# Two attentions in one kernel: exponentials turned in head pairs, scores by quadrant, division after the value products

## The diff under test

Both attentions: the exponentials are turned undivided, 64 keys of two heads in one 128x128 block, so 8 turns a tile instead of 16; `bd` is gone. In c: scores are computed by quadrants of 64 rows and 64 columns with a masked key of 4 heads; values are stored in pairs padded with zeros (`vbd`), written by four ScalarE copies; one value product covers two heads of one sequence, and VectorE divides the 128x256 result by the sums; the bias of V is added after the division and the output bias ahead of time, both by GpSimd. In d: the two engines divide halves of the exponentials in place; the value products run by halves of 64 rows, with each sequence apart. The turned context of c has a buffer of its own, and the weight splits of d are all done in steps 2 to 10 of c.

```diff
 def c_project(t):
-                for w in (1, 0):
...
+                for w, out, done in ((1, bank[0][:, D:2 * D], c_k), (0, bank[1][:, 0:D], None)):
...
 def c_scores(t):
-                pe.wait_ge(c_kbd, 4 * t + 4)
+                pe.wait_ge(c_kbd, 2 * t + 2)
                 for k in range(KC):
-                    for b in range(2):
-                        mm = pe.matmul(bank[2 + k][S * b:S * b + S, :], qkT[:, q, 0, k * P + S * b:k * P + S * b + S],
-                                       kbd[:, k, b, :], start=True, stop=True)
+                    for r in range(2):
+                        rows_ = slice(S * r, S * r + S)
+                        for b in range(2):
+                            mm = pe.matmul(bank[2 + r][S * b:S * b + S, k * D:(k + 1) * D],
+                                           qkT[rows_, q, 0, k * P + S * b:k * P + S * b + S],
+                                           kbd[rows_, q, k, b, :], start=True, stop=True)
+            def c_turn_attn(t):
+                pe.wait_ge(s_exp, t + 1)
+                for u in range(2):
+                    after(pe, (c_cA, c_cD)[u], t)
+                    for i in range(4):
+                        mm = pe.transpose(bank[6 + u][:, i * P:(i + 1) * P],
+                                          e_c[t % 2][:, (4 * u + i) * P:(4 * u + i + 1) * P], ident)
+                    mm.then_inc(c_t, 1)
 def c_values(t):
-                for u in range(4):
-                    after(pe, (s_cA, s_cD)[u % 2], 2 * t + u // 2 + 1)
-                    for h in range(4 * u, 4 * u + 4):
-                        mm = pe.matmul(bank[4][:, h * HDC:(h + 1) * HDC], aT[:, h * P:(h + 1) * P],
-                                       vs_c[:, t % 4, h * HDC:(h + 1) * HDC], start=True, stop=True)
+                for i in range(NH // 2):
+                    if i % 4 == 0:
+                        pe.wait_ge((c_cA, c_cD)[i // 4], t + 1)
+                    for b in range(2):
+                        at_ = t % 2 * NH * S + i * P + S * b
+                        mm = pe.matmul(bank[4][S * b:S * b + S, i * 2 * HDC:(i + 1) * 2 * HDC], aT[:, at_:at_ + S],
+                                       vbd[t % 4][:, b * D + i * 2 * HDC:b * D + (i + 1) * 2 * HDC],
+                                       start=True, stop=True)
 def c_turn(t):
-                pe.wait_ge(c_cx, t + 1)
+                pe.wait_ge(c_cxb, t + 1)
 def d_values(t):
-                for kv in range(KV):
-                    after(pe, (s_cA, s_cD)[kv % 2], 2 * m + kv // 2 + 1)
-                    pe.matmul(attn_bank(m, kv), vs[:, m % 2, kv * HD:(kv + 1) * HD],
-                              aT[:, kv * 512:(kv + 1) * 512], start=True, stop=True).then_inc(d_av, 1)
+                for g in range(2):
+                    pe.wait_ge(s_cA, 2 * t + g + 1)
...
+                    for b in range(2):
+                        for kv in (2 * g, 2 * g + 1):
+                            rows_ = slice(S * (kv % 2), S * (kv % 2) + S)
...
+                            mm = pe.matmul(out, vs[rows_, t % 2, (2 * b + g) * HD:(2 * b + g + 1) * HD], p_v,
+                                           start=True, stop=True)
 ScalarE, step of c
                 if t0 < NT:
-                    copy_qk(t0)
+                    copy_qk(t0, 1)
+                    copy_qk(t0, 0)
+                    copy_v(t0)
+                if 0 <= t1 < NT:
+                    exps(t1, e_c[t1 % 2], 1.0 / math.sqrt(HDC))
                 if attn:
-                    copy_attn(t2, 0, (c_av, t2))
-                if 0 <= t1 < NT:
-                    exps(t1, 1.0 / math.sqrt(HDC))
+                    c_copy_attn(t2)
...
-                if s in (1, 2):
+                if 2 <= s < 8:
                     for i in range(2):
-                        split(wq_high, wq_low, 8 + 2 * (s - 1) + i, 512, in_wq, wq_hi)
-                if 3 <= s < 7:
-                    split(wo_high, wo_low, s - 3, 1024, in_wo, wo_hi)
+                        split(wq_high, wq_low, 2 * (s - 2) + i, 512, in_wq, wq_hi)
+                if 7 <= s < 11:
+                    split(wo_high, wo_low, s - 7, 1024, in_wo, wo_hi)
 VectorE
+            def c_scale(t):
+                dve.wait_ge(c_av, t + 1)
+                dve.wait_ge(s_rs, t + 1)
+                after(dve, c_ct, t)
+                nc.vector.tensor_tensor(cx.rearrange("p (h n) -> p h n", h=NH),
+                                        bank[4][:, 0:D].rearrange("p (h n) -> p h n", h=NH),
+                                        over_keys(rsum[:, t % 2, :], HDC), ALU.mult).then_inc(c_cx, 1)
...
 GpSimd
-                nc.gpsimd.tensor_tensor(v, e_v, r, ALU.mult).then_inc(s_ng, 1)
-                pool.wait_ge(s_ng, m + 1)
+                v = e_sb[:, NH // 2 * S:NH * S].rearrange("p (h k) -> p h k", k=S)
+                r = rsum[:, m % 2, NH // 2:NH].rearrange("p (h o) -> p h o", o=1).to_broadcast([P, NH // 2, S])
+                nc.gpsimd.tensor_tensor(v, v, r, ALU.mult).then_inc(s_ng, 1)
...
+                    nc.gpsimd.tensor_tensor(tile(X, t0), tile(X, t0), bo_row, ALU.add).then_inc(c_bo, 1)
+                if t2 >= 0:
+                    pool.wait_ge(c_cx, t2 + 1)
+                    nc.gpsimd.tensor_tensor(cx, cx, bv_row, ALU.add).then_inc(c_cxb, 1)
```

More of the change, by code:

```diff
@@ L33 @@
 KC = D // P
-KBD_SHARED = 1
+SLOTS_C = [8 * c + 4 * r + j for r in range(2) for c in range(2) for j in range(4)]
 E = 8
@@ L244, in build @@
             sem(n) for n in "b_lg b_log b_th b_gate b_h b_silu b_mul b_t b_tA b_tD b_y b_dif".split())
[L245 to L248, removed]
+        c_k, c_qkc, c_v, c_vc, c_kbd, c_sc, c_av, c_cx, c_cxb, c_ct, c_ctc, c_wo, c_bo, c_t, c_cA, c_cD = (
+            sem(n) for n in ("c_k c_qkc c_v c_vc c_kbd c_sc c_av c_cx c_cxb c_ct c_ctc c_wo c_bo c_t c_cA "
+                             "c_cD").split())
+        s_sub, s_exp, s_rs, s_nv, s_ng, s_t, s_cA = (
+            sem(n) for n in "s_sub s_exp s_rs s_nv s_ng s_t s_cA".split())
         d_z, d_ss, d_ms, d_rms, d_pj, d_rope, d_radd, d_vc, d_T, d_qc, d_sc, d_av, d_oA, d_oD, d_wo, d_xp = (
@@ L827, in _, with exps @@
                     b_copy(t1, 1)
-            def exps(m, scale):
+            def exps(m, e, scale):
                 act.wait_ge(s_sub, m + 1)
[L832 to L837, removed]
-            act.wait_ge(in_wc, 32)
@@ L841, in copy_qk @@
[L841 to L849, removed]
+                nc.scalar.activation(e, e, ACT.Exp, scale=scale).then_inc(s_exp, 1)
@@ new lines, in d_copy_attn, with c_copy_attn, copy_qk @@
+            def d_copy_attn(t, u):
+                act.wait_ge(s_t, 2 * t + u + 1)
+                after(act, d_av, 4 * t)
+                nc.scalar.copy(aT[:, u * 512:(u + 1) * 512], bank[4 + u]).then_inc(s_cA, 1)
+            def c_copy_attn(t):
+                act.wait_ge(c_t, 2 * t + 1)
+                after(act, c_av, t - 1)
+                at_ = t % 2 * NH * S
+                nc.scalar.copy(aT[:, at_:at_ + 512], bank[6]).then_inc(c_cA, 1)
+            act.wait_ge(in_wc, 32)
+            def copy_qk(t, w):
+                src = bank[0][:, D:2 * D] if w else bank[1][:, 0:D]
+                act.wait_ge(*((c_k, t + 1) if w else (c_v, t + 1)))
+                after(act, *((c_kbd, 2 * (t - 1)) if w else (c_sc, t - 1)))
+                for n in range(KC):
+                    nc.scalar.activation(qkT[:, t % 2, w, n * P:(n + 1) * P], src[:, n * P:(n + 1) * P], ACT.Identity,
+                                         bias=bqk[:, 2 * w + n:2 * w + n + 1]).then_inc(c_qkc, 1)
@@ new lines, in copy_v @@
+            def copy_v(t):
+                act.wait_ge(c_v, t + 1)
+                after(act, c_av, t - 3)
+                for b in range(2):
+                    for half_ in range(2):
+                        src = bank[1][S * b:S * b + S, D:2 * D].rearrange("p (i x n) -> p i x n", i=NH // 2, x=2)
+                        dst = vbd[t % 4][S * half_:S * half_ + S, b * D:(b + 1) * D].rearrange(
+                            "p (i x n) -> p i x n", i=NH // 2, x=2)
+                        ins = nc.scalar.copy(dst[:, :, half_, :], src[:, :, half_, :])
+                ins.then_inc(c_vc, 1)
@@ L865, in _ @@
             copy_x(NT, bank[0], (c_x, NT))
+            act.wait_ge(zeroed, 4)
             for s in range(NT + 3):
@@ L932, in _ @@
                     after(act, d_av, 4 * (t1 - 1))
-                    nc.scalar.copy(vs[:, t1 % 2, :], bank[1]).then_inc(d_vc, 1)
+                    for b in range(2):
+                        for half_ in range(2):
+                            src = bank[1][S * b:S * b + S, :].rearrange("p (g x n) -> p g x n", g=2, x=2)
+                            dst = vs[S * half_:S * half_ + S, t1 % 2, b * 2 * HD:(b + 1) * 2 * HD].rearrange(
+                                "p (g n) -> p g n", g=2)
+                            ins = nc.scalar.copy(dst, src[:, :, half_, :])
+                    ins.then_inc(d_vc, 1)
                 if t0 < NT:
@@ L943, in _ @@
                         after(act, d_wo, t2)
```

(39 more changed lines are left out.)

204 lines of the change are left out of this document (80 added, 124 removed).

## The program it belongs to

```python
x = x + xattn0(layernorm(x), ctx)              # sigmoid attention, no weights
x = x + moe0(layernorm(x))                     # 8 experts of 176, all computed here
x = x + xattn1(layernorm(x), ctx)              # 16 heads of 16, biases bq bk bv bo
x = x + block(layernorm(x))                    # attention, then 8 experts of 896, top 2

def xattn1(q, kv):                             # per head h
    Q, K, V = q @ Wq.T + bq, kv @ Wk.T + bk, kv @ Wv.T + bv
    attn = softmax(Q @ K.T / sqrt(16))
    return concat(attn @ V) @ Wo.T + bo
def attention(x):                              # 16 heads of 128, 4 key/value heads
    h = rmsnorm(x) * ln_w
    q, k = rope(h @ wq), rope(h @ wk)
    attn = softmax(causal(q @ k.T / sqrt(128)))
    return concat(attn @ (h @ wv)) @ wo + x
```

## Baseline

| what | before |
|---|---|
| time, median of 3 (lowest to highest) | 771.99 us (766.58 to 772.57) |
| the profiled execution: its time 770.7 us is its span | 770.7 us |
| TensorE matmul busy | 683.6 us, 89% |
| VectorE busy | 386.0 us, 50% |
| ScalarE busy | 235.0 us, 30% |
| GpSimd busy | 209.3 us, 27% |
| chain that ended last | PE 62%, DVE 14%, issue 8%, POOL 7%, DMA 6%, ACT 2% |
| cross-attention, two tiles: start of scores 224.41 to 252.64 us | 28.2 us |
| second attention, one tile: the same gap at 427.94 and 457.22 us | 29.3 us |
| last value products of c / first projection of d start | 284.95 / 294.12 us |

### Profiler output for the unedited kernel

The page is one execution under the profiler, slowest core; times in us unless marked ns, Lnnn a source line. Parts: engine busy times, 40 slices in busy tenths (PEclk is TensorE's granted clock), DMA queues, the critical chain, the costliest instruction groups (busy, mean ns, idle before and its releaser), DMA issues.

```text
span 770.7 us, 12556 instructions
## 1 busy us (share of the span) xinstructions
PE 683.6 (89%) x4030; PEld 529.4 (69%) x4031; DVE 386.0 (50%) x856; ACT 235.0 (30%) x480; POOL 209.3 (27%) x259
## 2 busy tenths in 40 slices
PE   6799999967999988899998998878499999999991
PEld 4499999945777676687776776766266666666661
DVE  4765465437577556765696786753411111111114
ACT  2632232214334224235324324333122222222220
POOL 2101010026546423533544534522101111011110
PEclk9989999988789777999999999997599999999996
DMA  8499000060000000000000000212203333344105
GB/s 336 167 238 199 2 1 1 1 271 3 0 1 1 1 1 1 1 1 1 1 15 16 0 15 15 93 66 92 107 28 109 141 142 148 155 170 162 35 21 171
DMA packets 21169, 56.43 MB, mean 73 GB/s; under 512 B 3104, under 2 KB 16032, under 8 KB 19456
## 3 DMA queue, kind: packets, MB, share of 16 engines
q1 hardware_dynamic: 19440, 51.19, 20.1%
q0 software_dynamic: 1680, 4.60, 1.6%
HBM read 77.49 MB, written 14.07 MB: 119 GB/s over the span
## 4 chain that ended last, share of the span: by engine, by line
PE 62%; DVE 14%; issue 8%; POOL 7%; DMA 6%; ACT 2%; SPq 0%; DVEq 0%; POOLq 0%; ACTq 0%
PE p L367 9%; PE p L709 7%; PE psc L709 7%; PE p L725 6%; POOL R L1535 6%; PE p L518 4%; DMA WM<-in_w_f_dram 4%; PE psc L367 4%; PE p L480 3%; PE p L624 2%; PE psc L507 2%; PE psc L602 2%; PE p L613 2%; DVE mx L1161 2%; PE p L492 1%
## 5 line engine op out<-in xcount | busy, mean ns | idle before, releaser
L1400 DVE TENSOR_TENSOR R<-R,psc 128x448 f32<-128x448 f32 x40 | 24.9, 621 | 125.3 <-PE psc L709 122.1
L367 PE MATMUL p<-WM_halves,xT_halves 128*128 128x352 f32 (+1 forms) x224 | 73.9, 378 | 0.0
L709 PE MATMUL p<-WM,R 128*128 (+1 forms) x160 | 69.0, 554 | 2.6 <-DMA WM<-in_w_f_dram 2.1
L709 PE MATMUL psc<-WM,R 128*128 (+1 forms) x160 | 67.9, 548 | 0.0
L1476 POOL TENSOR_TENSOR bd<-e_sb,rsum 64x1024 f32<-64x1024 f32 x16 | 40.8, 2552 | 97.7 <-DVE rsum L1170 97.7
L725 PE MATMUL p<-WM,R 128*128 x266 | 60.5, 379 | 0.0
L1535 POOL TENSOR_TENSOR R<-R 128x512 f32<-128x512 f32 x40 | 51.0, 1289 | 32.5 <-DVE R L1276 19.7
L725 PEld LDWEIGHTS p<-WM,R 128*128 128x128 f32 x266 | 50.7, 190 | 12.8 <-issue 7.0
L970 ACT COPY R<-p 128x384 f32<-128x384 f32 (+1 forms) x39 | 20.7, 530 | 108.4 <-PE p L718 108.4
L624 PE MATMUL p<-WM_halves,R_halves 128*128 128x256 f32 x384 | 50.7, 289 | 3.1 <-DVE R_halves L1337 3.1
L624 PEld LDWEIGHTS p<-WM_halves,R_halves 128*128 128x128 f32 x384 | 47.2, 192 | 8.4 <-issue 8.4
(11 more groups left out here) (193 smaller groups left out, 1388.1 us busy)
## 6 DMA issues: line engine op xcount, KB each, us to landing
WM<-in_w_f_dram SPq DMA_DIRECT2D x21, 2688.0 KB, 10.1
slots<-cst SPq DMA_DIRECT2D x64, 128.5 KB, 6.5
WM<-in_w_qkv_dram SPq DMA_DIRECT2D x1, 3072.0 KB, 11.2
WM<-in_w_b_dram SPq DMA_DIRECT2D x1, 2816.0 KB, 12.2
R<-slots SPq DMA_DIRECT2D x21, 128.5 KB, 2.1
WQ<-in_ctx_a_dram SPq DMA_DIRECT2D x8, 256.0 KB, 4.4
WM<-in_w_o_dram SPq DMA_DIRECT2D x1, 2048.0 KB, 15.7
WQ<-expert_out SPq DMA_DIRECT2D x8, 256.0 KB, 4.7
```

Of the source, the lines that this page charges most:

```text
L367: mm = pe.matmul(out, half(a), half(b), start=(n == 0), stop=(n == len(terms) - 1))
L709: mm = pe.matmul(bank[2 * w + n][:, 0:HF], hsT[:, u, k * P:(k + 1) * P], WM[:, bass.ds(slot + o, HF)], start=(k == 0), stop=(k == KC - 1))
L1400: nc.vector.tensor_tensor(act_f[:, u, n * HF:(n + 1) * HF], silu_f[:, n, :], bank[2 + n][:, 0:HF], ALU.mult).then_inc(f_mul, 1)
```

## Forecast, written ahead of the run

The prediction took TensorE to lead both attentions (busy 93% and 90%). From 772 us it took 22 for the cross-attention, 3 for the boundary and 13 for the second attention: 734 us, 8 times in 10 between 712 and 757.

## Timing with the edit

The kernel now needs 6.6% less time.

The changed kernel takes 718.27 us (717.77 to 720.74, 4 runs) against 769.29 us (764.75 to 772.57, 4 runs) of the kernel before, timed beside it: a ratio of 0.934, 95% interval 0.929 to 0.940. The profiled execution took 717.8 us, its span 715.7. The forecast was 734 us, range 712 to 757.

What follows compares the result with a forecast made beforehand.

Steps and rivals of the forecast that it cites:

- TensorE leads in the cross-attention: Cross-attention: TensorE busy 93% of 250 to 290 us, DVE 55%, so TensorE work taken out should move the end.
- The value products lose 2.4 us a tile: Cross-attention: value products with half the weight columns and still 32 records go from 4.3 to 1.9 us a tile.
- The scores lose 0.7 us: Cross-attention: quadrant scores, half the rows and columns each but twice as many, go from 3.1 to 2.4 us a tile.
- The turns lose 1.2 us: Cross-attention: half of the turns go, 19.0 us over 8 tiles halved, minus 1.2 us a tile.
- Of 4.3 us saved, 2.8 arrive: Cross-attention: 2.8 of 4.3 us saved a tile arrive, 22 us, as value products wait for ScalarE's exponential and copies.
- The freed boundary: Between the two attentions: weight splits no longer stand there, which gives about 3 us.
- Second attention: 2.2 us a tile saved, 1.6 arrive, 13 us: Second attention: turns 2.4 to 1.2 us, value products 1.0 less; 1.6 of 2.2 us a tile arrive, 13 us.
- The expert stage is untouched: Expert stage, from 520 us on: no change in time.
- The strongest other side: the clock falls further: Cross-attention: granted clock, already 0.76, falls with smaller products, adding 51 us, 785 us; slower by over 1%: 0.04.

## Afterwards

### Why the kernel became faster, and where the prediction was right and wrong

The kernel went from 769.3 to 718.3 us mainly because the cross-attention fell from 131.1 to 94.5 us, two thirds of the whole gain. There TensorE's work became much smaller, with less work for VectorE and GpSimd beside it, and the stage ran less of the time at the low clock.

*The work.* With TensorE's old amount of full-clock work put back into the changed kernel and nothing else, the stage took 111.9 us and the kernel 735.6. So at least 17.4 us of the 36.6 are that work; that run had the better clock of the two, 0.96 against 0.88. A full-clock step went from 9.4 back to 12.2 us, where the kernel before has 12.8. But the smaller work would hardly have done it alone: with cheaper score and value products alone, in the kernel before, the one step at full clock in both fell only from 12.8 to 12.5 us, with VectorE busy 11.5 of it. The full-clock steps of that run took 11.0 to 12.5 us, those with the work put back 12.2, and those of the changed kernel, with both, 9.4. That run took off 1.6 of the 4.6 us. That the rest could not have arrived in full is argued, from VectorE busy 9.8 and 11.5 us in its first two steps, and was not run.

*The clock.* Between the first and the last value products it was 0.82 before, 0.93 changed and 1.00 with the work put back. Before, three steps with the low clock took 8.2 us more than three of 12.8; the most that it can have cost is 17.0 us there (0.18 x 94.2), against 4.4 in the changed kernel. The cheaper products in the kernel before raised it to 0.94. Of the 16.9 us that the stage gained there (131.1 to 114.2; the kernel 767.4 to 753.2), 11.5 lie in those three steps. The clock was never switched by itself, so its price is open between these figures.

*The other parts.* From the first projection to the first value products the stage took 27.5 us before, 22.9 changed and 22.8 with the work put back. These 4.6 us go with neither TensorE's work nor the clock (0.81 and 0.80 there). Before, that part holds 2.8 us of waiting for GpSimd's masked key and a wait of 3.1 for VectorE's addition to the values; which part of the change gives the 4.6 us was not run.

Point by point:

- *TensorE leads in the cross-attention, so work taken out moves the end.* Right, in part. With the work put back the stage took 111.9 us instead of 94.5, and cheaper products in the kernel before took it from 131.1 to 114.2. But the lead was narrow at full clock, where VectorE was busy 10.3 of 12.8 us; the VectorE share of 55% that the prediction went by, from 250 to 290 us, is a mean over slower low-clock steps and the end of the stage. (TensorE's share there, put at 93%, is 94%: 37.54 of 40 us.)
- *The value products lose 2.4 us a tile.* Too small as a mean, 4.3 to 1.3 us, but close at full clock: 3.64 to 1.12, 2.5 less. The price of 1.9 us was too high: the row that it was taken from, 2.1 us for 64 records of 64 columns, gives 1.05 for 32. The 4.3 was too high as well, as it holds low-clock tiles.
- *The scores lose 0.7 us, from 3.1 to 2.4.* This is the step that was mis-sized most: they fell from 3.1 to 1.2 us. The 3.1 was taken as the cost of the work; it is a mean of tiles with 1.94 us at full clock and 3.68 at half. At full clock the loss was 0.85, near the 0.7, with both ends of the difference far lower. The four quadrants overlap more than was counted (1.09 us at full clock; 1.96 with full rows). The Trainium skill's page "TensorEngine Tiling (Array Packing)", section Tiling Modes, lists the 64x64 mode as four tiles and says that different tiles can run matmuls in parallel. The trace agrees: they took 1.09 us, and by an estimate of 0.22 us for one full-array record the 16 would take 3.5 one after another, 3.2 times as long.
- *The turns lose 1.2 us.* Right: 2.4 to 1.15, and 2.27 to 1.04 at full clock.
- *Of 4.3 us saved, 2.8 arrive, because ScalarE's copies and exponential stand ahead of the value products.* The mechanism was right: the value products wait 12.9 us in all for ScalarE. At full clock a tile lost 4.6 us of TensorE work and a step fell by 3.4, three quarters, where the prediction had two thirds. By the means it was 6.1 saved and 4.6 arrived (36.6 / 8); the difference is mainly the clock and the 4.6 us ahead of the first value products, to both of which the prediction gave nothing. The changed step of 9.36 us stayed the same with 0.87 us more TensorE work in its scores, and with the maximum over the scores taken twice, which left VectorE busy 8.86 us instead of 8.20, so neither engine fills it; ScalarE is busy 5.5 and GpSimd 4.6 us of it. The trace shows one round through all four engines, with the four value copies (1.06 us) and the bias addition on GpSimd (1.10 us) in it, both brought by the change. That this round sets the step was read, not tried.
- *The freed boundary gives about 3 us.* Not shown. From the last value products to the second attention it took 9.3 us before and 8.1 changed, 1.2 less. With the splits' schedule alone as before, the kernel took 720.9 us (717.7 to 726.2, so the ranges touch) and the stage 95.2, 0.7 more.
- *Second attention: 2.2 us a tile saved, 1.6 arrive, 13 us.* Close: a full step fell by 1.8 us (29.28 to 27.48), and the stage by 16.4. The value products became 1.7 us cheaper a tile, and none of it arrived. With 2 us of extra products put behind them in each tile the kernel took 718.3 us, unchanged, as the output products wait for VectorE's subtraction either way (2.5 us where it was 0.8). The turns' 1.2 us would be most of the 1.8; that was not run alone, and the remaining 0.6 is open.
- *The expert stage is untouched.* Right: 219.2 and 218.6 us.
- *The strongest other side: the clock falls further.* It rose, from 0.81 to 0.88 in the cross-attention. That smaller products and more waiting mean a lower clock was wrong here: the changed full-clock steps have TensorE idle 2.2 of 9.36 us at a clock of 1.00. Before, the clock fell while TensorE was busy without a pause in value products of 128 weight columns and 16 moving ones; the same products kept the full clock in the tile before. Two runs that put TensorE's work back and differ only in the value products stood at 0.96 with 64 weight columns and at 0.76 with 128 in most, so their form bears on the clock. Which property of it does was not isolated. The Trainium skill's page "TensorE: Matmul & The Clock Gate", section "HAM oscillation — how this bites in real kernels", ties the lower clock to waits of TensorE between groups of matmuls. In this trace the fall has no such wait in it, with 4.40 us of matmuls busy in a window of 4.40, and the longest pause in the step before was 0.62 us.

The sum of 734 us was 16 too high, because the cross-attention gave 36.6 us instead of 25 and the second attention 16.4 instead of 13. Its savings of work were nearly right at full clock, and partly by luck, as both ends of two of the differences were off. What it left out is the clock as a gain, and the faster start of the cross-attention.

### What to carry to other kernels

Before costing a group of matmuls from its busy time, look at single ones in the timeline and at the clock beside them: a mean of 3.1 us here was 1.94 at one level and 3.68 at the other. Compare kernels by steps at the same clock: cheaper products in the old kernel gained 16.9 us in the stage, yet only 0.3 in the one step that ran at full clock in both. When the leading engine's work is cut, look at how full the second engine is in such a step, for the saving arrives only as far as that one's work goes down too. Beyond that the next limit can be a round of short dependent pieces over several engines. Loading one engine alone tests it: here 0.87 us more on TensorE, or 0.66 on VectorE, did not move the step. Products of 64 by 64 on four quadrants, with many of one shape in a row, paid here; mixing 128-column and 64-column products within a loop took 0.79 us where 0.51 was estimated from each alone.

### What the runs showed of the hardware

- Four 64x64 quadrants: 16 float32 records of 256 moving columns took 1.09 us, two column halves of full rows 1.96, both at full clock.
- 32 records of value products with 64 weight columns and 32 moving ones took 1.12 us, with 128 and 16 3.64 us, both at full clock. The column halves of two sequences alternate in the first, so overlap may be part of it.
- Four 128-column and two 64-column records in turn took 0.79 us where blocks of one shape give 0.51 as an estimate; the 128-column records had 32 moving columns in turn and 16 in their block.
- The granted clock fell to 1.2 GHz inside an unbroken row of value products (0.80 mean over 4.4 us, then 0.50 for 3.7 us). With the products of 64 columns issued three times, 2.99 us without a break, it was 1.00 from the first to the last value products. With 128 columns in most of the value products the stage's clock was 0.76, with 64 in all 0.96.
